# Projection weights loaded first, warm-up matmuls, and two weight pieces moved from the token steps to the turned halves

### Which function is being tuned?

```python
patches = x.reshape(b, C, h, P, w, P).transpose(0, 2, 4, 3, 5, 1).reshape(b, 36, 768)
z = _layernorm(patches, ln1_g, ln1_b)
z = einsum('bnp,pe->bne', z, W_proj) + b_proj
z = _layernorm(z, ln2_g, ln2_b)
h = concatenate([cls, z], axis=1) + pos_emb            # 64 x 37 x 256
# attention: latent queries and keys with a rotary part, 16 heads, softmax, Wo
h = h + attn(_layernorm(h))
# experts: router, top 2 of 8, y_e = LN(x + (gelu(x Wi + bi) * sigmoid(x Wg + bg)) Wo + bo)
h = h + ffn(_layernorm(h))
```

### What was edited?

The two halves of the projection weights are now the first transfer of each queue, with a semaphore for each half. The load of rows 0 and the small tiles goes behind them, the table of constants behind piece 1. ScalarE scales in the order 3, 4, 5, 0, 1, 2 and tells of each slice; TensorE, after 14 matmuls of ones that nothing reads, sums each slice as it comes. The bias row of the projection (12 matmuls on the same weights) and the two additions that use it go behind the first token step. Seven pieces instead of nine go with the token steps. Pieces 7 and 8 are rounded in chunk 0 and are stored ahead of the first copy of a turned half; pieces 9 and 10 are stored ahead of the second one and of its wait for the last turned tokens; 11 to 14 go with halves 2, 3, 5 and 6. Fifteen pieces are still done ahead of attention.

```diff
--- before.py
+++ after.py
@@ -51,8 +51,9 @@
 RAW_BUFFERS, HI_BUFFERS = 4, 3
 PAIRS = GROUPS // 2
 PART_BEGIN = 2
-PARTS_TOKENS = PAIRS - PART_BEGIN
-TURN_PARTS = {0: 9, 2: 10, 3: 11, 4: 12, 6: 13, 7: 14}
+PARTS_TOKENS = 7
+TURN_PARTS = {0: 9, 1: 10, 2: 11, 3: 12, 5: 13, 6: 14}
+TAIL_PARTS = (7, 8)
 PARTS_BEFORE = 15
 X_AHEAD = 3
 TURNED = 4
@@ -256,7 +257,7 @@
         bank = [two_banks[i // 2][:, i % 2 * 512:i % 2 * 512 + 512] for i in range(8)]
 
         S = {n: sem(n) for n in (
-            "const_loaded colb_loaded wproj_loaded rows_loaded tiles_loaded weights_loaded part_hi part_lo "
+            "const_loaded colb_loaded wproj_loaded wproj_more rows_loaded tiles_loaded weights_loaded part_hi part_lo "
             "zeroed mv_set ones_set "
             "w_scaled_c sums_ps w_ready c_ps c_ready rows_ready "
             "shift_c ssq_c ln_c std_ready z_ps z_c z_st_c t_c h_c h_st_c "
@@ -382,11 +383,12 @@
 
         @block.sync
         def _(sp):
+            sp.dma_start(wproj_sb[:, 0:3, :], w_proj[0:384, :].rearrange("(k p) n -> p k n", p=128)).then_inc(S["wproj_loaded"], 16)
             sp.dma_start(colb[:, :], cols_pack).then_inc(S["colb_loaded"], 16)
-            sp.dma_start(wproj_sb[:, 0:3, :], w_proj[0:384, :].rearrange("(k p) n -> p k n", p=128)).then_inc(S["wproj_loaded"], 16)
+            sp.wait_ge(S["wproj_loaded"], 16)
+            sp.wait_ge(S["wproj_more"], 16)
             sp.dma_start(rowb[:, :], rows_pack[0:2 * DIM].partition_broadcast(128)).then_inc(S["rows_loaded"], 16)
             sp.dma_start(tiles_sb[:, :, :], row_tiles).then_inc(S["tiles_loaded"], 16)
-            sp.dma_start(const[:, :], consts).then_inc(S["const_loaded"], 16)
 
             def part_of(dram, q):
                 return dram[q // 2 * 128:q // 2 * 128 + 128, q % 2 * PART:q % 2 * PART + PART]
@@ -414,6 +416,7 @@
             sp.dma_start(wvo_sb[:, :, :], wv_o.rearrange("(k p) n -> p k n", p=128)).then_inc(S["weights_loaded"], 16)
             sp.dma_start(wr_sb[:, :, :], w_router.rearrange("(k p) n -> p k n", p=128)).then_inc(S["weights_loaded"], 16)
             load_part(1)
+            sp.dma_start(const[:, :], consts).then_inc(S["const_loaded"], 16)
             sp.dma_start(wd_sb[:, :, :], wd.rearrange("(k p) n -> p k n", p=128)).then_inc(S["late_loaded"], 16)
             sp.dma_start(wq_sb[:, :], wq).then_inc(S["late_loaded"], 16)
             sp.dma_start(wk_sb[:, :, :], wk.rearrange("(k p) n -> p k n", p=128)).then_inc(S["late_loaded"], 16)
@@ -437,13 +440,15 @@
                         sp.dma_start(to, turned[hp * 64:hp * 64 + 64, m % TURNED, h, :]).then_inc(S[f"moved{m % TURNED}"], 16)
 
             sp.wait_ge(S["keys_zeroed"], 1)
+            for q in TAIL_PARTS:
+                parts(q)
             for m in range(2 * CHUNKS):
                 if m == 1:
+                    parts(TURN_PARTS[0])
+                    parts(TURN_PARTS[1])
                     sp.wait_ge(S["x1T_ready"], PAIRS)
-                if m == 0:
-                    parts(TURN_PARTS[m])
                 move_turned(m)
-                if m > 0 and m in TURN_PARTS:
+                if m > 1 and m in TURN_PARTS:
                     parts(TURN_PARTS[m])
 
             sp.wait_ge(S["zeroed"], 1)
@@ -606,6 +611,8 @@
                 pool.tensor_copy(lat_wide[:, g % 2, :, :, :], latT[:, :, g * TOKENS:(g + 1) * TOKENS].unsqueeze(2).broadcast_to(
                     [128, PER_GROUP, PER_GROUP, TOKENS])).then_inc(S["wide_c"], 1)
 
+            for q in TAIL_PARTS:
+                lower_part(q)
             for c in range(CHUNKS):
                 phase2(c)
 
@@ -743,15 +750,17 @@
                     need(act, "ssq_c", s + 1)
                     load_rows(s + X_AHEAD)
 
-            act.dma_start(wproj_sb[:, 3:6, :], w_proj[384:768, :].rearrange("(k p) n -> p k n", p=128)).then_inc(S["wproj_loaded"], 16)
+            act.dma_start(wproj_sb[:, 3:6, :], w_proj[384:768, :].rearrange("(k p) n -> p k n", p=128)).then_inc(S["wproj_more"], 16)
             load_cols(0)
-            load_rows(0)
             act.wait_ge(S["colb_loaded"], 16)
             A(table_end[0:1, 0:1], colb[0:1, 0:1], ACT.Sqrt, scale=0.0)
-            act.wait_ge(S["wproj_loaded"], 32)
-            for k in range(6):
-                ins = A(w_scaled[:, k, 0:DIM], wproj_sb[:, k, :], ACT.Copy, scale=colb[:, 10 + k:11 + k])
-            ins.then_inc(S["w_scaled_c"], 1)
+            act.wait_ge(S["wproj_more"], 16)
+            for k in (3, 4, 5):
+                A(w_scaled[:, k, 0:DIM], wproj_sb[:, k, :], ACT.Copy, scale=colb[:, 10 + k:11 + k]).then_inc(S["w_scaled_c"], 1)
+            act.wait_ge(S["wproj_loaded"], 16)
+            for k in (0, 1, 2):
+                A(w_scaled[:, k, 0:DIM], wproj_sb[:, k, :], ACT.Copy, scale=colb[:, 10 + k:11 + k]).then_inc(S["w_scaled_c"], 1)
+            load_rows(0)
             load_cols(1)
             load_rows(1)
             load_cols(2)
@@ -779,8 +788,12 @@
 
             for c in range(CHUNKS):
                 latents(c)
+                if c == 0:
+                    round_part(TAIL_PARTS[0])
                 if c < 3:
                     phase1(PAIRS + 1 + c)
+                if c == 0:
+                    round_part(TAIL_PARTS[1])
                 if c == 3:
                     A(table_end[0:1, 0:1], colb[0:1, 0:1], ACT.Exp, scale=0.0)
                 for m in (2 * c, 2 * c + 1):
@@ -992,17 +1005,18 @@
 
             v.wait_ge(S["mv_set"], 1)
             v.wait_ge(S["ones_set"], 2)
-            v.wait_ge(S["w_scaled_c"], 1)
+            v.wait_ge(S["w_scaled_c"], 6)
             v.wait_ge(S["sums_ps"], 1)
             for k in (0, 3):
                 v.scalar_tensor_tensor(w_scaled[:, k:k + 3, 0:DIM], bank[6][:, 0:DIM].unsqueeze(1).broadcast_to([128, 3, DIM]), -1.0 / PATCH_DIM,
                                        w_scaled[:, k:k + 3, 0:DIM], ALU.mult, ALU.add).then_inc(S["w_ready"], 1)
-            v.wait_ge(S["tiles_loaded"], 16)
-            v.wait_ge(S["rows_loaded"], 16)
-            v.tensor_tensor(add_rows[:, :], tiles_sb[0:ROWS, 1, :], tiles_sb[0:ROWS, 2, :], ALU.add).then_inc(S["rows_ready"], 1)
-            v.wait_ge(S["c_ps"], 1)
-            v.tensor_tensor(c_row[:, :], bank[7][0:ROWS, 0:DIM], b_proj[:, :], ALU.add).then_inc(S["rows_ready"], 1)
-            v.wait_ge(S["rows_ready"], 2)
+            def rows_of_sums():
+                v.wait_ge(S["tiles_loaded"], 16)
+                v.wait_ge(S["rows_loaded"], 16)
+                v.tensor_tensor(add_rows[:, :], tiles_sb[0:ROWS, 1, :], tiles_sb[0:ROWS, 2, :], ALU.add).then_inc(S["rows_ready"], 1)
+                v.wait_ge(S["c_ps"], 1)
+                v.tensor_tensor(c_row[:, :], bank[7][0:ROWS, 0:DIM], b_proj[:, :], ALU.add).then_inc(S["rows_ready"], 1)
+                v.wait_ge(S["rows_ready"], 2)
 
             def bias_and_router():
                 v.wait_ge(S["weights_loaded"], 16 * 2)
@@ -1035,6 +1049,8 @@
 
             for s in range(PAIRS + 1):
                 phase1(s)
+                if s == 0:
+                    rows_of_sums()
                 if s == 5:
                     bias_and_router()
             v.wait_ge(S["late_loaded"], 16 * 4)
@@ -1358,16 +1374,20 @@
         @block.tensor
         def _(pe):
             mm, tr = pe.matmul, pe.transpose
-            pe.wait_ge(S["wproj_loaded"], 32)
-            pe.wait_ge(S["colb_loaded"], 16)
-            for k in range(6):
-                ins = mm(bank[7][0:ROWS, 0:DIM], colb[:, 16 + k:17 + k].broadcast_to([128, ROWS]), wproj_sb[:, k, :], start=(k == 0), stop=(k == 5))
-            ins.then_inc(S["c_ps"], 1)
+            pe.wait_ge(S["ones_set"], 1)
+            for _ in range(14):
+                mm(bank[5][:, 0:128], ones_sb[:, :], ones_sb[:, :], start=True, stop=True)
             pe.wait_ge(S["ones_set"], 2)
-            pe.wait_ge(S["w_scaled_c"], 1)
-            for k in range(6):
-                ins = mm(bank[6][:, 0:DIM], ones_sb[:, :], w_scaled[:, k, 0:DIM], start=(k == 0), stop=(k == 5))
+            for i, k in enumerate((3, 4, 5, 0, 1, 2)):
+                pe.wait_ge(S["w_scaled_c"], i + 1)
+                ins = mm(bank[6][:, 0:DIM], ones_sb[:, :], w_scaled[:, k, 0:DIM], start=(i == 0), stop=(i == 5))
             ins.then_inc(S["sums_ps"], 1)
+
+            def rows_of_bias():
+                pe.wait_ge(S["colb_loaded"], 16)
+                for k in range(6):
+                    ins = mm(bank[7][0:ROWS, 0:DIM], colb[:, 16 + k:17 + k].broadcast_to([128, ROWS]), wproj_sb[:, k, :], start=(k == 0), stop=(k == 5))
+                ins.then_inc(S["c_ps"], 1)
 
             def tokens_in(s):
                 par = s % 2
@@ -1400,6 +1420,8 @@
 
             for s in range(PAIRS):
                 tokens_in(s)
+                if s == 0:
+                    rows_of_bias()
                 if s == 3:
                     bias_and_router()
                     pe.wait_ge(S["const_loaded"], 16)
```

### What does the profiler show before the change?

How to read it: one execution, slowest core, us unless ns; L and a number is a source line. 1 busy time by engine, 2 the same in 40 slices (tenths; PEclk the granted TensorE clock), 3 DMA queues, 4 the chain that set the end, 5 groups by cost and what they waited for, 6 DMA issues and landing times.

```text
span 821.4 us, 17099 instructions
## 1 busy us (share of the span) xinstructions
PE 748.7 (91%) x4304; PEld 625.1 (76%) x4305; DVE 564.2 (69%) x1566; ACT 454.6 (55%) x934; POOL 403.9 (49%) x440
## 2 busy tenths in 40 slices
PE   4998789879999999899999999997999999999981
PEld 3776545469898888468888888886888888888871
DVE  1685796447788887887676766774667677667762
ACT  1454733337687775455566655564555566656540
POOL 5132346567667663013445545552555455555533
PEclk9998989978999999989999999999999999999995
DMA  9999925877787777555859317547211124741111
GB/s 305 304 357 382 328 97 169 287 247 287 240 261 251 258 230 260 176 198 226 322 161 360 72 28 251 179 146 265 45 26 27 26 33 171 274 139 28 27 22 13
DMA packets 51069, 153.55 MB, mean 187 GB/s; under 512 B 9700, under 2 KB 25188, under 8 KB 44596
## 3 DMA queue, kind: packets, MB, share of 16 engines
q1 hardware_dynamic: 39156, 125.54, 42.5%
q0 software_dynamic: 8448, 11.72, 8.1%
q10 hardware_dynamic: 3392, 15.47, 5.4%
HBM read 98.99 MB, written 48.71 MB: 180 GB/s over the span
## 4 chain that ended last, share of the span: by engine, by line
PE 67%; DMA 12%; DVE 11%; issue 4%; SPq 3%; ACT 2%; POOL 1%; ACTq 0%; DVEq 0%; POOLq 0%
PE banks L1598 9%; PE banks L1600 8%; PE banks L1599 8%; PE banks L1616 5%; PE banks L1617 5%; PE banks L1618 5%; PE banks L1607 4%; DMA weight_lo<-raw_part 4%; PE banks L1463 3%; PE banks L1492 3%; PE banks L1502 3%; DMA raw_part<-expert_weights 3%; DMA up_sb<-weight_hi 2%; PE banks L1380 2%; DMA up_sb<-expert_rows 2%
## 5 line engine op out<-in xcount | busy, mean ns | idle before, releaser
L889 ACT ACTIVATE hid<-banks 128x512 f32<-128x512 f32 x88 | 52.6, 598 | 171.2 <-PE banks L1600 171.1
L1598 PE MATMUL banks<-up_sb,xsT_hi 128*128 x352 | 142.2, 404 | 5.7 <-issue 3.4
L1600 PE MATMUL banks<-up_sb,xsT_lo 128*128 x352 | 137.7, 391 | 0.0
L1599 PE MATMUL banks<-up_sb,xsT_hi 128*128 x352 | 137.6, 391 | 0.0
L577 POOL TENSOR_TENSOR raw_part<-raw_part,hi_part 128x512 fp32r<-128x512 f32 x72 | 90.0, 1270 | 71.0 <-DVE resid L965 37.0
L1276 DVE SCALAR_TENSOR_TENSOR hid<-gate_sb,hid 128x512 f32<-128x512 f32 x88 | 75.3, 855 | 68.9 <-ACT gate_sb L890 67.5
L1616 PE MATMUL banks<-down_sb,hidT_hi 128*128 x352 | 104.2, 296 | 2.7 <-ACT banks L884 2.6
L1617 PE MATMUL banks<-down_sb,hidT_hi 128*128 x352 | 100.5, 286 | 0.0
L1618 PE MATMUL banks<-down_sb,hidT_lo 128*128 x352 | 100.5, 285 | 0.0
L667 POOL TENSOR_TENSOR y_norm<-y_norm,down_sb 128x256 f32<-128x256 f32 x44 | 32.9, 748 | 117.0 <-DVE y_norm L1320 117.0
L675 POOL DMA_INDIRECT out<-y_out,x_token x44 | 70.4, 1599 | 36.7 <-POOL y_out L672 33.9
(11 more groups left out here) (219 smaller groups left out, 1711.1 us busy)
## 6 DMA issues: line engine op xcount, KB each, us to landing
raw_part<-expert_weights SPq DMA_DIRECT2D x36, 512.0 KB, 6.1
weight_hi<-hi_part SPq DMA_DIRECT2D x36, 512.0 KB, 5.1
weight_lo<-raw_part SPq DMA_DIRECT2D x36, 512.0 KB, 4.1
up_sb<-weight_hi SPq DMA_DIRECT2D x12, 1024.0 KB, 7.2
up_sb<-weight_lo SPq DMA_DIRECT2D x12, 1024.0 KB, 10.1
up_sb<-expert_rows SPq DMA_DIRECT2D x8, 1024.0 KB, 14.2
x_in<-patch_rows ACTq DMA_DIRECT2D x11, 672.0 KB, 10.3
xT<-patch_cols ACTq DMA_DIRECT2D x11, 666.0 KB, 9.2
```

The costliest lines, as they stand in the source:

```text
L1598: mm(dst, xsT[0][:, par, k, :], up_weight(e, t, 0, at, 512), start=False, stop=True, skip_group_check=True)
L1599: mm(dst, xsT[0][:, par, k, :], up_weight(e, t, 1, at, 512), start=False, stop=True, skip_group_check=True)
L1600: ins = mm(dst, xsT[1][:, par, k, :], up_weight(e, t, 0, at, 512), start=False, stop=True, skip_group_check=True)
```

### How fast was the old version?

| | |
|---|---|
| median of 3 runs | 820.51 us (818.3 to 823.32) |
| profiled execution, its own time | 823.2 us |
| its span | 821.4 us |
| busy share of the span: TensorE matmul, VectorE, ScalarE, GpSimd | 91%, 69%, 55%, 49% |
| mean granted TensorE clock | 0.958 |
| DMA share and rate, 0 to 10 us | 0.82, 248 GB/s |
| DMA share and rate, 10 to 20 us | 1.03, 369 GB/s |
| DMA share and rate, 20 to 40 us | 0.96, 294 GB/s |
| DMA share and rate, 60 to 80 us | 1.02, 390 GB/s |
| DMA share and rate, 100 to 110 us | 0.14, 52 GB/s |
| TensorE matmul busy, 60 to 80 us | 15.16 of 20 us |

### What was predicted before the run?

The prediction took the token steps as paced by transfers and the waits up to attention as running mostly over TensorE. Gains of 6.5 + 4.5 - 0.5 = 10.5 us gave 810 us, range 802 to 817 us.

### What happened to the run time?

The kernel now needs 0.56% more time.

The changed kernel took 820.39 us (median of 18 runs, 815.76 to 823.85) against 817.22 us of the kernel before (18 runs, 809.65 to 823.32): a ratio of 1.0056, 95% interval 1.0031 to 1.008, so it is slower by 0.3 to 0.8%. The ratios leave out the few executions of a slower state, so they are not the quotients of the medians given beside them (here that quotient is 1.0039). Two executions of one kernel differ by up to 14 us here. Two traces of the kernel before have spans of 821.4 and 818.1 us, and the trace after has 820.8 us.

What follows compares the result with a forecast made beforehand.

Steps and rivals of the forecast that it cites:

- the first chunks of the turned halves: Chunks 0 and 1, where ScalarE rounds four pieces with young loads: perhaps 1 us lost, entered in the sum as 0.5.
- The first token matmul near 12 us: Kernel start: first token matmul near 12 us instead of 19.31 us, with the bias row behind it for about 3 us.
- the head start of 7 us: Start: token steps are paced by transfers, so of 7 us only the DMA engines' idle time, about 3 us, is kept.
- Two pieces less: Token steps: 3 MB less, 8 us at 390 GB/s, but mostly a 3.60 us wait goes; with the start 6 to 7 us.
- Piece 13 and 14 no longer hold TensorE: Turned halves: earlier loads of both pieces remove ScalarE's waiting that held TensorE for 3.70 us; gain 4 to 5 us.
- The other side: Turned halves: four pieces ahead of the second copy delay them, token steps stay transfer-bound; 824 us; slower overall given 0.06.

### Why was the prediction wrong?

The prediction was 810 us, 802 to 817 us, with 0.66 on faster by over 1%. The kernel came out 0.56% slower, which is within 1% (0.28 had been put on that). The forecast counted down from 820.5 us, the median of three runs; over 18 runs the kernel before has 817.22 us, so some 3 us of the miss are in the starting point. The sum also takes off 0.5 us for the first chunks of the turned halves, where its own text says 1 us.

**Main cause.** The new start makes the kernel slower: with it alone the time was 1.0076 of before (1.0036 to 1.0116), while the new places of the pieces alone gave 0.9953 (0.9922 to 0.9984). That it is the head start itself that costs, within the new start, rests on one comparison: with the first token step put back from 10.94 to 16.11 us, by a fill on GpSimd and 24 matmuls that nothing reads, the changed kernel went from 1.0056 to 1.0004, which is 4.3 us, give or take 3 us (2.5 us by the quotients of the medians). Four other versions kept the early start: one loaded the constants first again, one held SyncE's bunch of loads (pieces 0 to 2, constants, attention weights) until 25 us, one loaded piece 2 ahead of the attention weights, and one left the warm-up matmuls out. They stood at 1.0021 to 1.0038, and none of them is resolved from that 1.0004.

The traces show what goes with the early start. From 10 to 50 us the DMA engines were busy nearly throughout in both kernels, but moved 327 GB/s before and 295 GB/s after. By queue, before and then after (packets, MB, share of 16 engines, 10 to 50 us; q10 is ScalarE's queue with the patches, q1 is SyncE's):

```profile
q10 hardware_dynamic: 1471, 7.40, 55.2%
q1 hardware_dynamic: 3185, 5.63, 44.2%
```

```profile
q10 hardware_dynamic: 1632, 8.18, 69.3%
q1 hardware_dynamic: 2501, 3.62, 34.1%
```

SyncE moved 3.62 MB instead of 5.63 MB. Its attention weights and pieces now run beside patch loads all the time; before, they went out from 20 us on, when the first three steps' patches had landed (the DMA share was 0.27 from 20 to 21 us), and the next patches were asked for only at 24.78 us. The same 384 KB of `wvo` took 4.2 us to land before and 16.8 us after; piece 2 was out at 25 us before, and its issue ended at 45.5 us after. ScalarE, which also does the steps' norms, then waited 7.14 and 11.75 us for pieces, and TensorE 7.74 us for the constants; its granted clock fell to 0.74 from 40 to 60 us, and its fifth step took 8.18 us instead of 5.45 us. The kernel that starts at 16 us moved 5.40 MB on SyncE's queue and 8.09 MB on ScalarE's in the same stretch. That this lower rate is what costs the time is argued and not shown. With SyncE's loads held until 25 us the rate was 326 GB/s at a ratio of 1.0026, and single traces don't place the loss: the token steps ended at 97.51 us in the changed kernel and at 97.52 us with the new places alone. Why the two queues together move less at a full busy share is not shown by any run. In the Trainium skill, DMA: Bandwidth & Descriptors, "Issuing engines are not separate DMA queues", transfers that ScalarE, SyncE or GpSimd start all run on the same 16 DMA engines and interleave; the landing times of `wvo`, 4.2 us without patches beside it and 16.8 us with them, agree.

Point by point:

- *The first token matmul near 12 us, the bias row back behind it for about 3 us.* Right: 10.94 us and 2.75 us.
- *Of the head start of 7 us only 3 us are kept, as the steps are paced by transfers.* This is the step that failed. It took the bytes per microsecond as given and asked only how long the DMA engines lay idle. They were not idle, but the order in which they were asked changed, and the rate fell by a tenth. The head start was worth less than nothing: 5 us of it cost about 4 us, give or take 3 us.
- *Two pieces less are 3 MB less in the token steps, and with the start that gives 6 to 7 us.* The size was wrong. In the kernel before, the stores of pieces 7 and 8 were issued at 89.42 and 93.16 us, when the last step had begun at 89.09 us, so most of their bytes moved behind the steps. Up to the end of the token steps the DMA engines moved 32.09 MB before and 31.24 MB after: 0.85 MB less, and not 3 MB. The rounding's waits grew from 15.5 to 22.0 us although two roundings had left. The new places alone gave 3.8 us in all; in which stage is not settled.
- *Piece 13 and 14 no longer hold TensorE in the turned halves, 4 to 5 us.* The mechanism was right and the gain was sized on the wrong path. The stall of 3.70 us and the slow matmuls behind it are gone, and from the first turned matmul to the first scores TensorE needed 66.5 us (97.51 to 164.02 us) instead of 71.4 and 69.3 us in the two traces before. But the stage ends with SyncE's copies. From the first turned matmul to the issue of the last copy it was 76.7 us after, and 79.0 and 75.6 us before: no gain outside what two executions differ by. The seven other traces with the new places have 75.1 to 76.2 us there, and the new start with the old places has 74.9 us. The stall turned into 7.33 us of waiting for GpSimd ahead of attention (2.64 us before), and GpSimd had waited for copies:

```profile
169.99 0.91 POOL L595 TENSOR_TENSOR turned<-rot 128x407 f32<-128x407 f32 x1 [5.09 <-DMA queries<-turned]
```

- *The other side: four pieces ahead of the second copy delay the turned halves, 824 us.* ScalarE did wait 6.11 us for piece 12 in front of the latents, but the new places alone made the kernel faster, so that was not the loss. The kernel did come out slower, but by the start, which this way to the other side did not name.

**What stays open.** The kernel that starts at 16 us still stands about 4 us behind the new places alone (1.0004 against 0.9953, intervals that just overlap), although its fifth step starts at nearly the same time (42.08 us against 41.69 us) and waits for no constants. A milder stall of SyncE's queue is one thing that is left; nothing there was isolated.

### What carries over to other kernels?

When a stage runs at a full DMA share, an earlier start of one stream may not be free: look up which queue gets the engines, and in which gap the other queue's transfers went out before, as the gap may be what carried them. A load that nobody needs for 20 us can still hold up the queue that the critical load stands in, so watch the length of the issues (0.3 to 0.8 us against 3 to 10 us here). And before a removed stall is counted as a gain, find what ends the stage last: here it was a queue of copies, not the engine that had stalled.

### What did the runs show of the hardware?

- SyncE's issues were long where its transfers landed slowly: 0.3 to 0.8 us each for ten transfers in a row in the kernel before (landing after 4 to 18 us), but 3 to 10 us each from the seventh one on beside patch loads (the whole bunch landing after 10 to 32 us).
- The rate at a busy share of 0.98 to 1.04 was no constant: 286 to 338 GB/s from 10 to 50 us in these kernels, for nearly the same transfers in another order.
- VectorE has two idle spells near 565 us, at the same instructions, with nothing waited for: 4.6 and 4.3 us in the changed kernel, 4.5 to 5.0 and 3.8 to 4.2 us in nine other traces. They were absent in the one kernel that put its first step back by 9 us with 8 fills and 8 waits more at the head of VectorE's program, whose stretch of experts was 7.7 us shorter. The profile lists queues that carry instructions, and one of them differs in that kernel alone. Here it is over the whole span, in the changed kernel and then in the one without the spells (packets, MB, share of 16 engines):

```profile
q14 instruction: 46, 0.38, 0.2%
```

```profile
q14 instruction: 31, 0.25, 0.1%
```

All ten traces with the spells have 46 packets, 3 or 4 of them between 540 and 580 us; the one without has 31, and none in that stretch. So the spells go with transfers of instructions; which engine those served, and whether the length of VectorE's program alone decides it, no run isolated. In the Trainium skill, Runtime: NRT & Kernel Launch, "Instruction fetch mechanics", a taken branch to a place outside the fetched window stalls until it is fetched; no run here shows whether there was such a branch. The kernel without the spells took 0.995 of before, which may not be read as a gain of the late start: with the 7.7 us added back it is about that of the changed kernel (812.62 + 7.7 = 820.3 us).
